# Gated delta rule decoder layer: step 0's decays spread by TensorE, feed-forward weights spread over the turns, two orders changed

**Profiler page.** The page is one execution under the profiler, slowest core; times in us unless marked ns, Lnnn a source line. Parts: engine busy times, 40 slices in busy tenths (PEclk is TensorE's granted clock), DMA queues, the critical chain, the costliest instruction groups (busy, mean ns, idle before and its releaser), DMA issues. The chain is left out here.

```text
span 336.8 us, 8566 instructions; the slowest of 8 cores (327.9 to 336.8 us)
## 1 busy us (share of the span) xinstructions
PE 287.0 (85%) x3114; PEld 232.0 (69%) x3114; DVE 227.8 (68%) x796; ACT 186.7 (55%) x527; POOL 175.8 (52%) x372
## 2 busy tenths in 40 slices
PE   7882977699999899889979989998996995998982
PEld 5771657487777776777758778767875675896752
DVE  0557784857997789679968969996895023142783
ACT  1621490727985466547566757767673476132633
POOL 7022872677087828783978587497857810000000
PEclk9977897958999799979999999999998797899998
DMA  5239208930242043105310810422002000000000
GB/s 156 85 56 229 95 9 207 260 134 2 78 173 66 0 125 129 64 0 167 96 57 2 252 63 2 154 101 63 2 2 64 0 3 2 2 1 2 0 2 32
DMA packets 20682, 24.74 MB, mean 73 GB/s; under 512 B 1728, under 2 KB 16224, under 8 KB 20640
## 3 DMA queue, kind: packets, MB, share of 16 engines
q1 hardware_dynamic: 20048, 23.99, 24.1%
q10 hardware_dynamic: 592, 0.20, 0.2%
HBM read 23.89 MB, written 0.29 MB: 72 GB/s over the span
## 5 line engine op out<-in xcount | busy, mean ns | idle before, releaser
L992 DVE SCALAR_TENSOR_TENSOR conv<-bank,taps_w,conv 128x254 f32<-128x254 f32 (+2 forms) x192 | 76.9, 469 | 3.9 <-ACT conv L757 3.5
L450 PE MATMUL bank<-xT,w_in 128*128 128x256 f32 x256 | 67.8, 413 | 6.3 <-DVE conv L992 5.5
L450 PEld LDWEIGHTS bank<-xT,w_in 128*128 128x128 f32 x256 | 49.9, 205 | 14.5 <-issue 7.6
L388 POOL TENSOR_TENSOR prod<-rowb,inv 128x120 f32<-128x120 f32 (+14 forms) x120 | 50.3, 419 | 16.8 <-DVE rowb L1046 0.2
L367 POOL TENSOR_TENSOR own<-AT,half_of 32x256 f32<-32x256 f32 x32 | 28.7, 897 | 53.6 <-DVE AT L1028 44.1
L391 POOL TENSOR_TENSOR inv<-inv,prod 128x120 f32<-128x120 f32 (+14 forms) x120 | 39.4, 328 | 9.4
L770 ACT ACTIVATE mixed<-conv 128x512 f32<-128x512 f32 x32 | 20.1, 629 | 36.5 <-DVE conv L992 36.5
L757 ACT ACTIVATE conv<-bank,taps_w 128x256 f32<-128x256 f32 x62 | 25.9, 469 | 20.5 <-PE bank L450 20.3
L615 PE MATMUL bank<-wo,xgT 128*128 128x256 f32 x128 | 31.4, 399 | 2.1 <-ACT xgT L825 2.1
L455 PE MATMUL bank<-w_in,xT 128*128 128x512 f32 x64 | 31.9, 622 | 0.0
L615 PEld LDWEIGHTS bank<-wo,xgT 128*128 128x128 f32 x128 | 24.7, 199 | 7.1 <-ACT xgT L825 3.8
(11 more groups left out here) (198 smaller groups left out, 532.0 us busy)
## 6 DMA issues: line engine op xcount, KB each, us to landing
w_in<-L_attn_W_qkvz SPq DMA_DIRECT2D x16, 512.0 KB, 6.5
w_in<-L_attn_W_qkvz SPq DMA_DIRECT2D x16, 256.0 KB, 3.9
egb<-eg_scratch SPq DMA_DIRECT2D x16, 256.0 KB, 6.6
wo<-L_attn_W_out SPq DMA_DIRECT2D x8, 512.0 KB, 4.2
w2s<-L_ffn_w SPq DMA_DIRECT2D x1, 704.0 KB, 9.0
w1s<-L_ffn_w SPq DMA_DIRECT2D x1, 640.0 KB, 10.5
w3s<-L_ffn_w SPq DMA_DIRECT2D x1, 640.0 KB, 8.4
x_sb<-x SPq DMA_DIRECT2D x1, 256.0 KB, 4.0
```

What stands on the lines that cost most here:

```text
L388: pool.tensor_tensor(pr, rowb[:, row_at[r]:row_at[r + 1]].rearrange("p (h t) -> p h t", t=n), inv[:, :, r:r + 1].to_broadcast([P, HB, n]), ...
L450: last = nc.tensor.matmul(bank[j % 2][:, i * TOK:(i + 1) * TOK], w_in[f.par][:, k, tile_of(j, i), :], xT[:, k, :], start=(k == 0), stop=(k ...
L992: dve.scalar_tensor_tensor(out=z[:, seqs, s:T], in0=y[:, seqs, 0:T - s], scalar=taps_w[:, TAPS - 1 - s, ch:ch + 1], in1=z[:, seqs, s:T], o ...
```

**Timings so far.**

| what | before |
|---|---|
| time, median of 3 runs | 340.47 us (338.63 to 346.09) |
| the profiled execution's own time | 338.57 us |
| its span, slowest core | 336.8 us |
| busy: PE, DVE, ACT, POOL | 287.0, 227.8, 186.7, 175.8 us |

**Reference program.**

```python
# L0_attn: x (16,128,256); 16 key heads, 32 value heads of 128
qkvz = hidden_states @ W_qkvz                       # 256 -> 12288
b_gate, a = jnp.split(hidden_states @ W_ba, 2, axis=-1)
mixed = _causal_conv_silu(jnp.concatenate([q, k, v], axis=-1), conv_weight)   # 4 taps, silu
beta = sigmoid(b_gate); g = -exp(A_log) * softplus(a + dt_bias)
q = _l2norm(q) * K ** (-0.5);  k = _l2norm(k)
def step(S, xs):                                    # scan over the 128 positions
    S = S * exp(g_t)[..., None, None]
    delta = (v_t - einsum('bhk,bhkv->bhv', k_t, S)) * beta_t[..., None]
    S = S + einsum('bhk,bhv->bhkv', k_t, delta)
    return S, einsum('bhk,bhkv->bhv', q_t, S)
x = o * silu(zg); x = x * rsqrt(mean(x * x) + EPS) * (1.0 + norm_weight)
attn = x @ W_out                                    # 4096 -> 256
# the layer
x = layernorm(x + attn)
x = layernorm(x + xattn(x, ctx, mask))
x = layernorm(x + ffn(x, w1, w2, w3))
# ffn: weight_quant(w): scale = 1/mean|w|; clip(round(w*scale), -1, 1)/scale; activations to 8 bits
```

**Change tried.**

- Turn -1: `spread_decays` on TensorE writes step 0's decays to two PSUM banks, by four products each of a one-hot column of the identity with `gb`; `scan_first` on VectorE reads them there, in two halves, ahead of the first `taps(a, 1)`. The sigmoid of beta moves ahead of the taps' copy, GpSimd's `half_of` behind the first `diag`. The load of `egb` remains for steps 1 to 7.
- The feed-forward weights are loaded, a matrix per turn, in turns 2 to 4, and the context in turn 5; ScalarE's absolute sums stand one in each of turns 3 to 5, and VectorE quantises all three in the last turn, ahead of `turn_inverse` and the last turn's `gate_out`.
- In every turn ScalarE does `set_u32` ahead of `silu(f, 3)`.
- The last turn turns 2 groups of weights in place of 5; `drain` has a new order on TensorE, ScalarE and VectorE.

The parts of the diff stand in the order SyncE, GpSimd, TensorE, ScalarE, VectorE; the three `drain` are those of the last three engines.

```diff
                 if f.it == 0:
                     sp.wait_ge(eg_opened, 1)
                     sp.dma_start(eg_dram, gb[:]).then_inc(eg_out, 16)
+                    return
+                if f.it == 1:
                     sp.wait_ge(eg_out, 16)
...
-            def load_feed_forward():
+            def load_feed_forward(n):
 
                 sp.wait_ge(tails, 3)
-                for dst, src in ((w1s, w1), (w3s, w3)):
-                    sp.dma_start(dst[:, 0:FC - 1, :], src[0:(FC - 1) * P, :].rearrange("(c p) d -> p c d", p=P)).then_inc(ffn_in, 16)
-                    sp.dma_start(dst[0:FR, FC - 1, :], src[(FC - 1) * P:F, :]).then_inc(ffn_in, 16)
-                sp.dma_start(w2s[:, :, 0:F], w2.rearrange("(k p) f -> p k f", p=P)).then_inc(ffn_in, 16)
+                if n < 2:
+                    dst, src = ((w1s, w1), (w3s, w3))[n]
+                    sp.dma_start(dst[:, 0:FC - 1, :], src[0:(FC - 1) * P, :].rearrange("(c p) d -> p c d", p=P)).then_inc(ffn_in[n], 16)
+                    sp.dma_start(dst[0:FR, FC - 1, :], src[(FC - 1) * P:F, :]).then_inc(ffn_in[n], 16)
+                else:
+                    sp.dma_start(w2s[:, :, 0:F], w2.rearrange("(k p) f -> p k f", p=P)).then_inc(ffn_in[n], 16)
+
+            def load_context():
...
+            def mask_halves():
+
+                pool.wait_ge(low_set, 1)
+                pool.tensor_scalar(half_of[:, 0, :], low[:, 0:1].to_broadcast([P, BASE]), 1.0, None, ALU.add).then_inc(eye_done, 1)
+                pool.tensor_scalar(half_of[:, 1, :], low[:, 0:1].to_broadcast([P, BASE]), -1.0, None, ALU.mult).then_inc(eye_done, 1)
+                pool.wait_ge(eye_done, 3)
...
+            def spread_decays():
+
+                pe.wait_ge(taps_ready, 1)
+                keep_busy(5)
+                pe.wait_ge(eg_opened, 1)
+                for h in range(2):
+                    for i in range(KH):
+                        v = 2 * i + h
+                        last = nc.tensor.matmul(bank[5 + h][:, i * TOK:(i + 1) * TOK], ident[0:HV, v:v + 1].to_broadcast([HV, P]), gb[:],
+                                                start=True, stop=True)
+                last.then_inc(eg_spread, 1)
...
             def drain(b, c):
 
-                turn_weights(5, 6)
                 x16(b)
-                turn_weights(6, 8)
+                turn_weights(2, 4)
                 merge16(b)
-                turn_weights(8, len(wt_all))
+                turn_weights(4, 5)
+                keep_busy(6, 5)
                 x32(b)
+                turn_weights(5, 7)
+                merge32(b)
+                turn_weights(7, 8)
+                x64(b)
+                turn_weights(8, 9)
+                merge64(b)
                 turn_out(None, b, c)
-                merge32(b)
+                solve(b)
+                turn_weights(9, len(wt_all))
+                read_out(b)
                 out_proj(c, 0)
-                x64(b)
-                keep_busy(4, 3)
-                merge64(b)
-                keep_busy(4, 3)
-                solve(b)
-                keep_busy(4, 3)
-                read_out(b)
                 out_proj(c, 1)
-                keep_busy(12, 3)
+                keep_busy(6, 6)
...
-                if f is not None and f.it == 2:
+                if f is not None and f.it == SUMMED:
                     sum_over_partitions()
...
+                        spread_decays()
                         gram(a, 0)
...
                 if f is not None and a is None:
-                    turn_weights(0, 5)
+                    turn_weights(0, 2)
...
             def drain(b, c):
 
-                copy_weights(4, 5)
+                set_u16(b)
                 roots(None, c)
+                copy_weights(0, 5)
+                set_u32(b)
                 copy_weights(5, 8)
-                set_u16(b)
+                set_u64(b)
+                copy_out(c)
+                copy_u(b)
                 copy_weights(8, len(wt_all))
-                copy_out(c)
-                set_u32(b)
-                set_u64(b)
-                copy_u(b)
                 square_out(b)
...
+                if b is not None:
+                    set_u32(b)
...
                     silu(f, 3)
-                if b is not None:
-                    set_u32(b)
...
-                if f is not None and f.it == 1:
-                    sum_weights(0)
+                if f is not None and 3 <= f.it <= 5:
+                    sum_weights(f.it - 3)
                 if b is not None:
                     copy_u(b)
                 if a is not None:
                     silu(a, 1)
-                if f is not None and f.it == 1:
-                    sum_weights(1)
-                if f is not None and a is None:
-                    copy_weights(0, 4)
...
-                dve.wait_ge(eg_ready[a.par], 32 * (a.turn + 1))
+                dve.wait_ge(eg_ready[a.par], 32 * (a.turn + a.par))
                 dve.wait_ge(diag_done, a.it + 1)
-                if a.it >= 1:
-                    dve.wait_ge(mt_done, a.it)
+                dve.wait_ge(mt_done, a.it)
                 dve.tensor_tensor_scan(W[:].rearrange("p h t -> p (h t)"), egb[a.par][:].rearrange("p h t -> p (h t)"),
                                        diag[:].rearrange("p h t -> p (h t)"), 0.0, ALU.mult, ALU.add).then_inc(w_done, 1)
...
+            def scan_first(a):
+
+                dve.wait_ge(eg_spread, 1)
+                dve.wait_ge(diag_done, 1)
+                for h in range(2):
+                    half = slice(h * G, (h + 1) * G)
+                    last = dve.tensor_tensor_scan(W[:, half].rearrange("p h t -> p (h t)"), bank[5 + h][:],
+                                                  diag[:, half].rearrange("p h t -> p (h t)"), 0.0, ALU.mult, ALU.add)
+                last.then_inc(w_done, 1)
...
             def drain(b, c):
 
+                set_l16(b)
                 variance(None, c)
-                set_l16(b)
+                set_t16(b)
                 norm_out(None, c)
-                set_t16(b)
                 set_x32(b)
...
-                if f is not None and 2 <= f.it <= 4:
-                    quantise_weights(f.it - 2)
                 if a is not None and a.it > 1:
                     taps(a, 0)
                 if f is not None:
                     query_eps(f)
-                if a is not None:
+                if f is not None and a is None:
+                    for n in range(3):
+                        quantise_weights(n)
+                    turn_inverse(f)
+                if a is not None and a.it == 0:
+                    scan_first(a)
+                    key_norms(a)
+                    scores(a, 0)
                     taps(a, 1)
-                    if a.it == 0:
-                        key_norms(a)
+                if a is not None and a.it > 0:
+                    taps(a, 1)
                     scan(a)
-                    if a.it == 0:
-                        scores(a, 0)
                 if b is not None:
                     gate_out(b)
-                if f is not None:
+                if f is not None and a is not None:
...
+            dve.wait_ge(beta_exp, NB)
+            dve.tensor_scalar(beta[:], beta[:], 1.0, None, ALU.add).then_inc(beta_out, 1)
+            dve.wait_ge(beta_out, 1)
+            dve.reciprocal(beta[:], beta[:]).then_inc(beta_out, 1)
```

More of the change, by code:

```diff
@@ L102, in attention @@
     NCH = (2 * KD + VD) // P
-    SHARED = STEPS - 1
+    SHARED, SUMMED = STEPS - 1, STEPS - 2
     XM = 3
@@ L182, in attention @@
         fac = sb("fac", [P, HB])
-        x_in, conv_in, small_in, nw_in, ffn_in, eg_out, mem_in = (
-            sem(n) for n in "x_in conv_in small_in nw_in ffn_in eg_out mem_in".split())
+        x_in, conv_in, small_in, nw_in, eg_out, mem_in = (
+            sem(n) for n in "x_in conv_in small_in nw_in eg_out mem_in".split())
+        ffn_in = [sem(f"ffn_in{n}") for n in range(3)]
         kq_ready, vz_ready, wo_ready, eg_ready = (
@@ L192, in attention @@
              "wo_scaled").split())
-        (xt_done, taps_turned, beta_done, a_done, sum_open, wsum_done, wt_done, proj_done, z1_proj, kk_done, kq_done, qt_done,
+        (xt_done, taps_turned, eg_spread, beta_done, a_done, sum_open, wsum_done, wt_done, proj_done, z1_proj, kk_done, kq_done, qt_done,
          vt_done, x_done, u_done, solved, o_done, xgt_done, outp_done) = (sem(n) for n in (
-             "xt_done taps_turned beta_done a_done sum_open wsum_done wt_done proj_done z1_proj kk_done kq_done qt_done "
+             "xt_done taps_turned eg_spread beta_done a_done sum_open wsum_done wt_done proj_done z1_proj kk_done kq_done qt_done "
              "vt_done x_done u_done solved o_done xgt_done outp_done").split())
@@ L246, in attention @@
         ctx_group = ([(m.ctx[:, b, k * P:(k + 1) * P], P, 0) for k in range(DC) for b in range(NB)], flat)
-        WT_BANKS = (2, 3, 0, 1, 6, 2, 3, 0, 1, 6)
+        WT_BANKS, WT_FREE = (2, 3, 0, 1, 6, 2, 3, 6, 2, 3), {5: 1, 6: 2, 7: 5, 8: 6, 9: 7}
```

(29 more changed lines are left out.)

**Predicted.** The prediction took PE to bound the steady turns and chains of dependent work the two ends; start 6, U32 4, sums -1.5 and drain 6 made 14.5 us off 340.5, or 326 us, with a range of 320 to 333.

**After the run.** The edit saved 5.8% of the run time.

The changed kernel took 318.48 us (median of 4 runs, 317.84 to 321.3), the kernel before, on the same chip, 339.95 us (median of 4). The medians differ by 21.5 us. The ratio of the two kernels' times is 0.9425, with a 95% interval of 0.9347 to 0.9503, which is 19.6 us of 340.5 and puts the changed kernel at 320.9 us.

What follows compares the result with a forecast made beforehand.

**What to carry to other kernels.**

An engine that is 85 to 90% busy is a bound only if nothing on it waits; count its named waits per turn, and where a wait occurs in just as many turns as some optional work on another engine, that work is probably on the path, and moving it may be worth the wait that it causes (here 1.55 us a turn, confirmed by moving it alone). Before moving work to a place where its engine idles, look at who shares that time: here the quantising slowed GpSimd on the chain of the last turn, and the sums stood ahead of a copy that TensorE needed. Where a chain of small dependent steps sets the end, start each step at once and put independent work behind it; then look at the slowest core, as here its granted clock took back all that this gave on the others.

**What the hardware showed that was not expected.**

GpSimd's `tensor_tensor` of 128x64 f32 took 0.32 us alone and 1.06 us while VectorE ran `tensor_scalar` from and to SBUF (128x1536 f32 in 0.96 to 1.02 us each). The Trainium skill, "GPSIMD Engine Reference", section 1 (Specifications), lists GpSimd's SBUF interfaces as shared with VectorE, with contention where VectorE runs in a 2-port mode or has two SBUF inputs. The trace agrees as far as the contention goes; the mode is not seen in it.

The cores of one execution differed by up to 7 us with the same instructions (309.3 to 316.1 us), and the slowest, which sets the time, was the one whose granted clock stayed at 0.52 for 20 us of the drain while another recovered after about 7.
